# A graph network kernel: the order of square, square root, copy and self product in the final join

## The edit

In the final join, the order of the pieces on three engines is new, and the tile of squares has two buffers. ScalarE squares block b, takes the root for block b-1 and copies the transpose of block b-2 in one step, and sends block b-4. PE transposes block b-2 and multiplies block b-3. VectorE sums the variance of block b-1, adds the self product of block b-4 and then normalises block b-1.

```diff
@@ -917,7 +917,7 @@
             own = sb(fold, "own", [NP, LO, F])
             lap = sb(fold, "lap", [NP, LO, F])
             xc = sb(fold, "xc2", [NP, 2, LO, F])
-            sq = sb(fold, "sq2", [NP, LO, F])
+            sq = sb(fold, "sq2", [NP, 2, LO, F])
             mean = sb(fold, "mean2", [NP, 2, LO])
             std = sb(fold, "std2", [NP, 2, LO])
             h2_sb = sb(fold, "h2_sb", [NP, C * F])
@@ -977,7 +977,7 @@
                         last = nc.tensor.matmul(lap_ps[0:NP, b % 2, 0:n * FW], of_bin[:, t, :], rows, start=(t == 0), stop=(t == KT - 1))
                     last.then_inc(combined, 1)
 
-                def own_part(b):
+                def turned(b):
                     lo, n = blocks[b]
                     pe.wait_ge(h2_ready, b + 1)
                     if b >= 2:
@@ -986,6 +986,9 @@
                         last = nc.tensor.transpose(t_ps[:, b % 2, a * NP:(a + 1) * NP], h2_sb[:, (lo + a * QL) * F:(lo + a * QL) * F + P],
                                                    ident[0:NP, 0:NP])
                     last.then_inc(self_t, 1)
+
+                def own_part(b):
+                    lo, n = blocks[b]
                     pe.wait_ge(self_c, b + 1)
                     if b >= 2:
                         pe.wait_ge(agg_ready, b - 1)
@@ -995,12 +998,14 @@
                     last.then_inc(self_ready, 1)
 
                 pe.wait_ge(of_ready, 1)
-                for b in range(len(blocks)):
-                    combine(b)
-                    if b >= 2:
-                        own_part(b - 2)
-                own_part(len(blocks) - 2)
-                own_part(len(blocks) - 1)
+                B = len(blocks)
+                for b in range(B + 3):
+                    if b < B:
+                        combine(b)
+                    if 0 <= b - 2 < B:
+                        turned(b - 2)
+                    if 0 <= b - 3 < B:
+                        own_part(b - 3)
 
             @block.scalar
             def _(act):
@@ -1015,10 +1020,15 @@
                     act.dma_start(sums_tab[first + n * LAST:first + (n + 1) * LAST, :].rearrange("k (p f) -> p k f", f=FW),
                                   sums2_sb[:, n % 4]).then_inc(out2[n % 4], 16)
 
+                def square(b):
+                    lo, n = blocks[b]
+                    act.wait_ge(centered2, b + 1)
+                    if b >= 2:
+                        act.wait_ge(var_ready2, b - 1)
+                    nc.scalar.activation(sq[:, b % 2, 0:n, :], xc[:, b % 2, 0:n, :], ACT.Square).then_inc(squared2, 1)
+
                 def deviation(b):
                     lo, n = blocks[b]
-                    act.wait_ge(centered2, b + 1)
-                    nc.scalar.activation(sq[:, 0:n, :], xc[:, b % 2, 0:n, :], ACT.Square).then_inc(squared2, 1)
                     act.wait_ge(var_ready2, b + 1)
                     nc.scalar.activation(std[:, b % 2, 0:n], mean[:, b % 2, 0:n], ACT.Sqrt, scale=1.0 / F,
                                          bias=eps_col[0:NP, :]).then_inc(std_ready2, 1)
@@ -1037,17 +1047,16 @@
                     act.dma_start(agg_tab[0:NP * C, :].rearrange("(p c) f -> p (c f)", p=NP)[:, lo * F:(lo + n) * F],
                                   x_sb[:, lo:lo + n, :].rearrange("p c f -> p (c f)")).then_inc(nodes_out, 16)
 
-                for b in range(len(blocks)):
-                    if b >= 2:
+                B = len(blocks)
+                for b in range(B + 4):
+                    if b < B:
+                        square(b)
+                    if 0 <= b - 1 < B:
+                        deviation(b - 1)
+                    if 0 <= b - 2 < B:
                         own_copy(b - 2)
-                    deviation(b)
-                    if b >= 3:
-                        keep(b - 3)
-                B = len(blocks)
-                own_copy(B - 2)
-                own_copy(B - 1)
-                for b in range(B - 3, B):
-                    keep(b)
+                    if 0 <= b - 4 < B:
+                        keep(b - 4)
 
             @block.vector
             def _(dve):
@@ -1073,10 +1082,13 @@
                     dve.wait_ge(x_ready, b + 1)
                     center(dve, x_n, mean[:, b % 2, 0:n], xc[:, b % 2, 0:n, :], centered2)
 
+                def variance(b):
+                    lo, n = blocks[b]
+                    dve.wait_ge(squared2, b + 1)
+                    nc.vector.tensor_reduce(mean[:, b % 2, 0:n], sq[:, b % 2, 0:n, :], axis=AX, op=ALU.add).then_inc(var_ready2, 1)
+
                 def new_h(b):
                     lo, n = blocks[b]
-                    dve.wait_ge(squared2, b + 1)
-                    nc.vector.tensor_reduce(mean[:, b % 2, 0:n], sq[:, 0:n, :], axis=AX, op=ALU.add).then_inc(var_ready2, 1)
                     dve.wait_ge(std_ready2, b + 1)
                     normalise(dve, std[:, b % 2, 0:n], xc[:, b % 2, 0:n, :],
                               h2_sb[:].rearrange("p (c f) -> p c f", f=F)[:, lo:lo + n, :], h2_ready)
@@ -1089,15 +1101,15 @@
                                                    ALU.mult, ALU.add).then_inc(agg_ready, 1)
 
                 B = len(blocks)
-                for b in range(B):
-                    new_x(b)
-                    if b >= 1:
+                for b in range(B + 4):
+                    if b < B:
+                        new_x(b)
+                    if 0 <= b - 1 < B:
+                        variance(b - 1)
+                    if 0 <= b - 4 < B:
+                        add_own(b - 4)
+                    if 0 <= b - 1 < B:
                         new_h(b - 1)
-                    if b >= 3:
-                        add_own(b - 3)
-                new_h(B - 1)
-                for b in range(B - 3, B):
-                    add_own(b)
 
 
         win_out = sem("win_out")
```

## What the kernel has to compute

```python
h = jnp.maximum(_layernorm(x, axis=-1), 0.0)
x = x + _L0_gnn_ref(h, edge_weight, edge_index)   # segment sum of weight * (h[col] - h[row])
h = jnp.maximum(_layernorm(x, axis=-1), 0.0)      # (x - mean) / sqrt(var + eps)
x = x + _L1_gnn_ref(h, ...)                       # h_self + agg, for each node:
# self0 = hs @ Ws / sqrt(8);  self1 = einsum('nui,uw->nwi', hv, Wv) / sqrt(8);  h_self = [self0, self1]
# agg = segment sum over edges of messages made from h[src], edge_sh and an MLP of edge_radial
```

## Baseline

| | before |
|---|---|
| median of 3 runs (us) | 8732.5 (8731.45 to 8739.28) |
| the profiled execution's own time (us) | 8720.59 |
| its span (us) | 8718.8 |
| busy share: PE / DVE / ACT / POOL | 74% / 67% / 56% / 72% |
| mean granted clock of PE | 0.772 |
| combining matmuls of the join, first start to last end (us) | 4485.69 to about 4616.9 |
| last add of a self product to `x` ends (us) | 4627.37 |

### Profiler output for the unedited kernel

The page is one execution under the profiler, slowest core; times in us unless marked ns, Lnnn a source line. Parts: engine busy times, 40 slices in busy tenths (PEclk is TensorE's granted clock), DMA queues, the critical chain, the costliest instruction groups (busy, mean ns, idle before and its releaser), DMA issues. The chain is left out here.

```text
span 8718.8 us, 182949 instructions
## 1 busy us (share of the span) xinstructions
PE 6495.4 (74%) x46408; PEld 4528.7 (52%) x46408; DVE 5851.1 (67%) x21319; ACT 4881.3 (56%) x20807; POOL 6296.4 (72%) x6494
## 2 busy tenths in 40 slices
PE   4666666666766777777557888888888888888887
PEld 2333333334444444444445666666666666666666
DVE  6444444466666676677666777777777777777776
ACT  4666666666666666666404555555555555555555
POOL 4777777777777777777505777777777777777776
PEclk6666666676776676677668888888888888888888
DMA  4333333345555655655452222222222222222222
GB/s 163 111 99 101 107 104 101 101 134 149 149 146 157 177 147 143 157 145 140 123 143 51 44 44 42 43 44 44 44 44 44 43 42 44 44 44 44 44 41 47
DMA packets 990227, 791.18 MB, mean 91 GB/s; under 512 B 615722, under 2 KB 889243, under 8 KB 982983
## 3 DMA queue, kind: packets, MB, share of 16 engines
q1 hardware_dynamic: 580544, 502.87, 22.4%
q0 software_dynamic: 209152, 149.21, 7.7%
q10 hardware_dynamic: 200442, 138.01, 5.4%
HBM read 460.04 MB, written 331.50 MB: 91 GB/s over the span
## 5 line engine op out<-in xcount | busy, mean ns | idle before, releaser
L1193 POOL DMA_INDIRECT hs<-h_tab,idx_sb x3232 | 3073.6, 951 | 1312.0 <-issue 921.3
L889 POOL DMA_INDIRECT binned<-load_b,where x3232 | 3183.9, 985 | 1029.7 <-issue 949.0
L1237 PE MATMUL paths_ps<-w_sb,hid_sb 65*128 65x256 f32 x6472 | 1774.2, 422 | 616.8 <-DVE parts L1327 597.6
L1247 PE MATMUL acc_ps<-parts,onehot 128*128 128x248 f32 x6464 | 1795.5, 430 | 67.1 <-DVE parts L1327 66.5
L1237 PEld LDWEIGHTS paths_ps<-w_sb,hid_sb 65*128 65x128 f32 x6472 | 1303.2, 208 | 1025.3 <-DVE parts L1327 822.0
L1208 ACT ACTIVATE scaled<-hs,sh_sb 128x32 f32<-128x32 f32 x3232 | 773.6, 310 | 1826.4 <-DMA hs<-h_tab,idx_sb 1779.1
L1247 PEld LDWEIGHTS acc_ps<-parts,onehot 128*128 128x128 f32 x6464 | 1439.2, 223 | 313.7 <-DVE parts L1327 93.6
L626 PEld LDWEIGHTS rank_ps<-in_bin,ones_b 128*128 128x128 bf16 x2424 | 240.3, 115 | 1833.8 <-DVE in_bin L843 1293.2
L626 PE MATMUL rank_ps<-in_bin,ones_b 128*128 128x294 bf16 (+2 forms) x2424 | 449.2, 308 | 961.9 <-DVE in_bin L843 961.9
L1310 DVE TENSOR_TENSOR prod<-paths_ps,scaled 128x256 f32<-128x256 f32 x2424 | 877.3, 417 | 325.6 <-ACT scaled L1208 325.6
L1215 ACT ACTIVATE dist<-iota_row,delta 128x128 f32<-128x128 f32 x3232 | 1019.9, 386 | 0.0
(11 more groups left out here) (184 smaller groups left out, 8982.3 us busy)
## 6 DMA issues: line engine op xcount, KB each, us to landing
hid_sb<-hidden SPq DMA_DIRECT2D x406, 256.0 KB
dig_sb<-digits SPq DMA_DIRECT2D x202, 512.0 KB
hidden<-hid ACTq DMA_DIRECT2D x202, 512.0 KB
feed<-binned SPq DMA_DIRECT2D x94, 800.0 KB, 5.8
binned<-load_b,where POOLq DMA_INDIRECT x3232
hs<-h_tab,idx_sb POOLq DMA_INDIRECT x3232, 2.3
binned<-zeros SPq DMA_DIRECT2D x41, 800.0 KB
binned<-zeros SPq DMA_DIRECT2D x27, 1075.0 KB
```

What stands on the lines that cost most here:

```text
L889: pool.indirect_dma_start(binned, bass.IndirectOffsetOnAxis(ap=where[:, c, t:t + 1], axis=0), load_b[:, c, t, :], None).then_inc(sent[c], 16)
L1193: pool.indirect_dma_start(hs[:, s, t, :], None, h2_tab, bass.IndirectOffsetOnAxis(ap=idx_sb[:, s, t:t + 1], axis=0)).then_inc(got[c], 16)
L1237: last = nc.tensor.matmul(paths_ps[:, c % 2, t, :], hid_sb[:, s, e:e + P], w3_sb[:], start=True, stop=True)
L1247: last = nc.tensor.matmul(acc_ps[:, s, 0:RC], onehot[:, c % 2, t, :], parts[:, c % 2, t, :], start=(q == 0 and t == 0), stop=(q == CH - 1 ...
```

## Timing with the edit

The edit saved 0.59% of the run time.

| | before | after |
|---|---|---|
| median (us) | 8731.98 (8729.79 to 8739.28, 4 runs) | 8681.3 (8676.28 to 8683.91, 4 runs) |
| ratio of the times, 95% interval | | 0.9941 (0.993 to 0.9953) |
| span of the profiled execution (us) | 8718.8 | 8682.1 |
| join: start of the first combining matmul (us) | 4485.69 | 4507.16 |
| join: end of the last add of a self product (us) | 4627.37 | 4595.19 |

The kernel is 50.7 us faster. In the two profiled executions the join is 53.65 us shorter, while their spans differ by 36.7 us: the one of the changed kernel began its join 21.5 us later. Nothing ahead of the join was changed. Over the seven kernels traced in this study, all the same up to the join, it begins between 4485.69 and 4508.01 us, and what follows it takes 4083 to 4091 us.

The account below looks back on a forecast made before the run. PE was taken to set the pace in the final join, held by waits for ScalarE's copy; 47.6 us from eight steps, 0.9 us from the last block and 1.5 us from the drain make 50 us, giving 8682 us, range 8674 to 8697 us.

Parts of the forecast that it names:

- That ScalarE's copy, queued behind a square root, held PE: Final join: PE waits 4.06 to 4.31 us a step for ScalarE's copy; these waits sum to 38.4 us.
- the distance between transposes and product: Join, PE: transposes come one step before the product, so ScalarE copies during the next combining matmuls, taking the wait off PE.
- That the matmuls behind a wait run slower and would not any more: Join, PE: product 1.36 us against 0.90 us after a wait, granted clock 0.88; without a gap it should stay up.
- The sum: Whole join: 47.6 us, 0.9 us and about 1.5 us, in sum 50 us, all on the path.
- eight steps: Join: about 110 us before; seven of 7.9 us and one of 7.1 us take 62.4 us, 47.6 us less.
- the last block: End of the join: the shorter last block gives 0.9 us.
- the drain: End of the join: transposes no longer queue behind products, about 1.5 us gained, an estimate.
- the step without the wait: Join, PE: 6.65 + 0.42 + 0.90, about 7.9 us with overlap, where self products started 13.9 us apart.
- That neither VectorE nor the transfers bind: Join step: VectorE busy 4.81 us, DMA share about 0.55 in 7.9 us, so neither should bind.
- That the stage behind the join could fall into a worse rhythm: Rival, stage of some 4,090 us behind the join: 1.4% longer costs 57 us, time 8740 us; slower overall: 0.01.

## Looking back

### Why the prediction was right, and which term of it was off

**The main cause.** The kernel is 50.7 us faster because PE no longer stands between transposing a block and multiplying it with the self weights. Before, it stood 4.06 to 4.6 us in a step, 38.8 us over the join, and its matmuls behind each wait were slow. To remove this takes one part of the change, the place of the self product on PE: with that part alone the kernel took 8679.22 us, against 8681.3 us with the whole change and about 8732 us before; with all but that part it took 8733.57 us.

**That ScalarE's copy, queued behind a square root, held PE.** Right, and shown from the other side. In a step of the kernel before, ScalarE's root waited for VectorE's variance sum, the copy followed it, and PE's product began at 4568.59 us, when the copy had ended:

```profile
4567.68 0.30 ACT L1023 ACTIVATE std<-mean,eps_col 98x12 f32<-98x12 f32 x1 [12.53 <-DVE mean L1079]
...
4568.12 0.42 ACT L1031 ACTIVATE h_t<-t_ps 128x294 f32<-128x294 f32 x1
```

With PE's old order, the copy ahead of square and root, and VectorE's add of the product one step earlier than in the change, the wait fell to 0.51 us and the kernel took 8682.75 us. Moving the copy alone was not enough on top of the changed VectorE order (8722.73 us): PE then waited 3.98 us for the add that frees its PSUM buffer. The prediction put the gain on the distance between transposes and product, which was right, and said nothing of whether the other moves were needed. They were not; beside PE's new order they changed neither the step (7.56 us with and without them) nor the time.

**That the matmuls behind a wait run slower and would not any more.** Right. Of the 53.65 us by which the join got shorter, 18.35 us are less busy time of the same 316 matmuls (0.8 us of it in the first combining matmuls, which come ahead of all these waits), and the granted clock over the join rose from 0.85 to 0.97 of the full 2.4 GHz. That idling is the reason was shown by filling the wait with unused matmuls: each step held 3.3 us more work and yet took 12.1 us in place of 13.9 us, at a granted clock of 1.00 in place of 0.88. The Trainium skill, page "TensorE: Matmul & The Clock Gate", section "Why this matters for your kernels", asks for no long idle gaps between bursts of matmuls, since the engine drops back to its lower rate by them. The traces agree: with PE's old order alone put back, the eight combining matmuls behind a wait of 4.07 us took 4.52 us; with the copy and the add moved as well, behind a wait of 0.51 us, they took 2.82 us.

**The sum.** The prediction had 47.6 us for eight steps, 0.9 us for the last block and 1.5 us for the drain, what follows the last combining matmul. The eight steps went from 109.99 to 59.84 us (50.15 us), the last block from 5.59 to 4.65 us (0.94 us), the drain from 10.43 to 8.67 us (1.76 us); the first two steps gave 0.8 us more, a faster clock at the first matmuls that the change has no hand in. The term that was off is the step without the wait: taken as 6.65 + 0.42 + 0.90, about 7.9 us, measured 7.56 us. The lengths of rows were added, but matmuls overlap: the product starts 0.25 us behind the start of transposes that are 0.42 us long, and the combining matmuls start 0.66 us behind the start of a product that is 0.82 us long. Over seven steps that is 2.4 us. In the drain PE met a new wait of 3.3 us for VectorE's new rows, which the estimate of 1.5 us did not speak of; PE's waits there fell only from 4.57 to 3.53 us, and the drain still came out at 1.76 us less. That the forecast of 8682 us lies 0.7 us from the measured 8681.3 us is in part luck: the sum of 50 us fell 3.65 us short of the join's gain in the traces, and the interval of the medians, a gain of 41 to 61 us, cannot tell the two apart.

**That neither VectorE nor the transfers bind.** Right for the steps: VectorE is busy 4.58 us in a step of 7.56 us, and the DMA share in the step is 0.55, as forecast. In the drain PE does wait for VectorE, 3.3 us, as said above.

**That the stage behind the join could fall into a worse rhythm.** It did not: what follows the join took 4091.4 us in the trace before and 4086.9 us after, and 4083 to 4091 us in all seven traces.

### What to carry to other kernels

When an engine hands a piece to another and needs it back, look at what stands ahead of the piece in the other engine's order: 0.4 us of copying cost 4 us of waiting because it stood behind work that had just been released. Either move the piece ahead of that work, or, with fewer moves, put a whole step of the busiest engine's own work between handing over and taking back. A wait of about 4 us on PE cost more here than its length: the slow matmuls behind the waits were about a third of what the join gained. And when one such wait goes, see which buffer's release is the next in line before counting the gain.

### What the runs showed of the hardware that had not been expected

That idle time of PE makes its next matmuls slow had been expected. Filling PE's wait with work that nobody uses made the kernel's join 11.3 us shorter (130.35 us against 141.68 us), although the matmul instructions in it rose from 316 to 426.

What had not been expected is that the lower rate does not begin with the wait and does not last a fixed part of the step. In one step of the kernel before, the granted clock was 1.00 from the transposes to the end of the wait of 4.31 us, 0.63 over the product behind it, 0.68 over the first eight combining matmuls and 1.00 over the next twelve. Its place also varies from step to step at the same wait. With PE's old order put back alone, the product behind a wait of 4.07 us took 0.90 us in six steps and 1.60 us in two, and the eight combining matmuls behind it 4.49 to 4.65 us. With ScalarE's copy first and the add left where the change puts it, PE waited 3.98 us in each of five steps in a row; over these the product got shorter, from 1.57 to 1.02 us, and the eight combining matmuls longer, from 3.52 to 4.41 us.
